# Routing pieces of VectorE moved ahead of the reciprocal, and GpSimd's scatters moved between its additions

### What does this kernel compute?

```python
xn = _layernorm(x, axis=-1)
# attention
q, k, v = xn @ Wq + bq, xn @ Wk + bk, xn @ Wv + bv          # per head, DK = 64
scores = einsum('bhqd,bhkd->bhqk', q, k) / sqrt(dk)
attn = softmax(scores + mask, axis=2)
heads @ Wc + bc
# experts
logits = xt @ gate_w.T
scores = softmax(logits); biased = scores + gate_b
idx = top_k(biased, 2)[1]                                   # weights are scores at idx
h1 = xt @ w1[e].T + b1[e]; h3 = xt @ w3[e].T + b3[e]
a = swiglu(h1 * h3); y = a @ w2[e].T + b2[e]
routed = sum of weight * y over the two experts; shared = the same with sw1, sw3, sw2
x = x + attention + routed + shared
```

### What was edited?

VectorE's turn: the logit sums, the token statistics and the routing stand ahead of the reciprocal of the denominators, where they stood at the turn's end. The softmax of the gate and the first choice are in two turns, and the first slot rows have a turn of their own, so each half of the routing has more turns. The turns in which expert weights are transposed are others. GpSimd: the scatters of the second half are spread 1, 1, 2, 3 over the four turns of a sequence where they were 0, 1, 1, 5, start one turn later, and one of them is issued ahead of the second addition of a turn; those of the first half start a turn later, with 8 in turn 26.

```diff
-        w13_turns = (2, 3, 6, 7, 10, 11, 14, 15)
-        w2_turns = (18, 19)
-        max_at, first_at, second_at = (9, 22), (10, 23), (11, 24)
-        count_at, place_at, place_second_at = (12, 25), (13, 26), (14, 27)
+        w13_turns = (3, 6, 7, 10, 15, 19, 22, 23)
+        w2_turns = (26, 27)
+        max_at, softmax_at, first_at, second_at = (9, 22), (10, 23), (11, 24), (12, 25)
+        count_at, place_at, place_first_at, place_second_at = (12, 25), (13, 26), (14, 27), (15, 28)
...
         def scatters_at(h, k):
             if h == 0:
-                return (4 if k in group_turns or k == 26 else 6) if 14 <= k <= 26 else 0
-            return (0, 1, 1, 5)[k % DS] if k >= DS * FIRST_R else 0
+                return (4 if k in group_turns else 6 if k < 26 else 8) if 15 <= k <= 26 else 0
+            return (1, 1, 2, 3)[k % DS] if k >= DS * FIRST_R + 1 else 0
...
# GpSimd
-            def scatter_slots(h, k):
+            def scatter_slots(h, k, first, end):
 
                 n0 = sum(scatters_at(h, x) for x in range(k))
-                for n in range(n0, min(n0 + scatters_at(h, k), 2 * HT)):
+                for n in range(n0 + first, min(n0 + end, 2 * HT)):
...
                 for i in range(2):
                     if duo(k + 2).routed:
                         gather(duo(k + 2), i)
+                    if i == 1:
+                        scatter_slots(1, k, 0, min(1, scatters_at(1, k)))
                     if duo(k - 3).routed:
                         add_tile(duo(k - 3), i)
+                scatter_slots(1, k, 1, scatters_at(1, k))
                 if k % DS == 2 and k > DS:
                     add_seq(k // DS - 1)
-                for h in range(HALVES):
-                    scatter_slots(h, k)
+                scatter_slots(0, k, 0, scatters_at(0, k))
...
# VectorE
                 if u.there:
                     unit_clip(u)
+                if group_at(k - 1) is not None:
+                    sum_logits(group_at(k - 1))
+                g = stats_at(k)
+                if g is not None:
+                    ins = statistics(g)
+                    if g == GROUPS // 2 - 1:
+                        ins.then_inc(rstd_done, 1)
+                        add_eps(1)
+                if stats_at(k - 1) == GROUPS // 2 - 1:
+                    invert_std(1)
+                for h in range(HALVES):
+                    if k == max_at[h]:
+                        subtract_max(h)
+                    if k == softmax_at[h]:
+                        gate_softmax(h)
+                    if k == first_at[h]:
+                        choose_first(h)
+                    if k == second_at[h]:
+                        choose_second(h)
+                    if k == place_at[h]:
+                        place(h)
+                    if k == place_first_at[h]:
+                        place_first(h)
+                        assert steps_done[0] == RT_STEPS * h + RT_FIRST, steps_done[0]
+                    if k == place_second_at[h]:
+                        place_second(h)
                 invert_denom(k)
                 scale_values(k)
...
                 if at(w13_turns, k) is not None:
                     split_w13(at(w13_turns, k), p_o)
-                g = stats_at(k)
-                if g is not None:
-                    ins = statistics(g)
-                    if g == GROUPS // 2 - 1:
-                        ins.then_inc(rstd_done, 1)
-                        add_eps(1)
-                if stats_at(k - 1) == GROUPS // 2 - 1:
-                    invert_std(1)
-                if group_at(k - 1) is not None:
-                    sum_logits(group_at(k - 1))
-                for h in range(HALVES):
-                    if k == max_at[h]:
-                        subtract_max(h)
-                    if k == first_at[h]:
-                        gate_softmax(h)
-                        choose_first(h)
-                    if k == second_at[h]:
-                        choose_second(h)
-                    if k == place_at[h]:
-                        place(h)
-                        place_first(h)
-                        assert steps_done[0] == RT_STEPS * h + RT_FIRST, steps_done[0]
-                    if k == place_second_at[h]:
-                        place_second(h)
```

### Where does the old version spend its time?

The page is one execution under the profiler, slowest core; times in us unless marked ns, Lnnn a source line. Parts: engine busy times, 40 slices in busy tenths (PEclk is TensorE's granted clock), DMA queues, the critical chain, the costliest instruction groups (busy, mean ns, idle before and its releaser), DMA issues.

```text
span 1239.3 us, 29206 instructions
## 1 busy us (share of the span) xinstructions
PE 1133.6 (91%) x9216; PEld 975.3 (79%) x9216; DVE 740.2 (60%) x3358; ACT 865.9 (70%) x3118; POOL 586.3 (47%) x562
## 2 busy tenths in 40 slices
PE   3777987998799998999989999999999999999996
PEld 2666766777688887787878888888888888888885
DVE  6454476446666665555556566666666666666662
ACT  2446555655587786777777778787878787787874
POOL 2110313657245666566666555445444445444432
PEclk9788898998899999999999999999999999999998
DMA  9354330320112222221222222232222222222213
GB/s 241 112 167 139 99 96 12 110 74 27 25 25 27 32 36 31 33 36 25 37 31 33 41 42 31 30 102 40 40 35 38 36 35 27 33 38 38 39 17 84
DMA packets 91296, 68.00 MB, mean 55 GB/s; under 512 B 17822, under 2 KB 84819, under 8 KB 91004
## 3 DMA queue, kind: packets, MB, share of 16 engines
q0 software_dynamic: 38208, 23.38, 15.3%
q1 hardware_dynamic: 44620, 38.57, 10.4%
q10 hardware_dynamic: 8320, 4.19, 1.3%
HBM read 39.45 MB, written 35.01 MB: 60 GB/s over the span
## 4 chain that ended last, share of the span: by engine, by line
PE 58%; DMA 13%; issue 8%; ACT 7%; POOL 7%; DVE 6%; SPq 1%; POOLq 0%; ACTq 0%; DVEq 0%
DMA sum_dram<-yu,slots 11%; PE p_o L902 9%; PE p_sa L847 6%; PE p_acc L916 6%; ACT probs L654 4%; PE p_v L748 4%; PE p_h L748 4%; POOL slots_dram L534 3%; PE p_v L750 3%; PE p_sk L852 3%; PE p_v L749 3%; PE p_h L750 3%; PE p_h L749 3%; PE p_qk L748 2%; PE p_sb L847 2%
## 5 line engine op out<-in xcount | busy, mean ns | idle before, releaser
L654 ACT ACTIVATE probs<-masked_s,neg_max 128x256 f32<-128x256 f32 (+1 forms) x1024 | 451.9, 447 | 29.5 <-DVE neg_max L1215 29.4
L558 POOL DMA_INDIRECT sum_dram<-yu,slots x144 | 231.0, 1604 | 277.7 <-DMA sum_dram<-yu,slots 142.9
L642 ACT ACTIVATE qk<-p_qk 128x512 f32<-128x512 f32 x128 | 76.5, 597 | 276.8 <-PE p_qk L750 276.8
L1244 DVE TENSOR_TENSOR hgl<-p_h,h 128x256 f32<-128x256 f32 x208 | 88.3, 425 | 260.9 <-ACT h L674 260.9
L902 PE MATMUL p_o<-probs,vs 128*64 128x256 f32 (+1 forms) x2048 | 195.9, 333 | 3.1 <-DVE vs L1233 3.1
L654 ACT ACTIVATION_READ_ACCUMULATOR probs<-masked_s,neg_max 128x1 f32 x1024 | 198.2, 194 | 0.0
L852 PE MATMUL p_sk<-qk 64*128 64x128 f32 x1024 | 176.2, 294 | 0.0
L902 PEld LDWEIGHTS p_o<-probs,vs 128*64 128x64 f32 x2048 | 127.3, 137 | 58.7 <-DVE vs L1233 3.7
L545 POOL DMA_INDIRECT xu<-xn_dram,slots x144 | 143.2, 995 | 60.4 <-issue 39.9
L847 PE MATMUL p_sa<-qk 64*128 64x256 f32 x512 | 152.0, 419 | 3.6 <-issue 3.6
L852 PEld LDWEIGHTS p_sk<-qk 64*128 64x128 f32 x1024 | 149.6, 196 | 5.9
(11 more groups left out here) (197 smaller groups left out, 2807.9 us busy)
## 6 DMA issues: line engine op xcount, KB each, us to landing
xnT_dram<-xnT SPq DMA_DIRECT2D x32, 256.0 KB, 2.5
xT<-xnT_dram SPq DMA_DIRECT2D x30, 256.0 KB, 2.7
xg<-in_L_attn_source SPq DMA_DIRECT2D x16, 256.0 KB, 3.2
xs<-in_L_attn_source ACTq DMA_DIRECT2D x8, 512.0 KB, 6.2
xn_dram<-xg SPq DMA_DIRECT2D x16, 256.0 KB, 3.6
sum_dram<-yout POOLq DMA_DIRECT2D x32, 128.0 KB
xu<-xn_dram,slots POOLq DMA_INDIRECT x144
sum_dram<-yu,slots POOLq DMA_INDIRECT x144
```

The source lines that it names most:

```text
L558: pool.indirect_dma_start(out=sum_dram[:, :], out_offset=bass.IndirectOffsetOnAxis(ap=slots[:, 2 * u.r + i, 0:1].bitcast(U32), axis=0), in ...
L654: ins = act.activation(probs[:, k % 2, x, hh, cols], masked_s[:, x, hh, cols], ACT.Exp, bias=neg_max[:, x, hh, kt:kt + 1], scale=-1.0, acc ...
L1244: dve.tensor_tensor(hgl[:, i, :], p_h[:, 0:2 * P], h3[:, i, :], ALU.mult).then_inc(hgl_done, 1)
```

### How long did it take before?

| what | value |
|---|---|
| median of 3 runs | 1238.7 us (1232.6 to 1239.75) |
| profiled execution, its own time | 1241.34 us |
| its span | 1239.3 us |
| TensorE matmul busy (PE) | 1133.6 us, 91% |
| VectorE busy (DVE) | 740.2 us, 60% |
| ScalarE busy (ACT) | 865.9 us, 70% |
| GpSimd busy (POOL) | 586.3 us, 47% |
| PE busy, granted clock, 90 to 160 us | 58.96 of 70 us, 0.90 |
| PE busy, granted clock, 160 to 230 us | 57.25 of 70 us, 0.90 |
| PE busy, granted clock, 230 to 300 us | 59.78 of 70 us, 0.99 |
| PE busy, granted clock, 300 to 370 us | 61.89 of 70 us, 0.91 |
| PE busy, granted clock, 520 to 600 us | 73.09 of 80 us, 1.00 |
| PE busy, granted clock, 800 to 1100 us | 300 of 300 us, 1.00 |

### Did it help?

The kernel now needs 6.2% less time.

The changed kernel takes 1161.07 us (median of 4 runs, 1159.17 to 1163.94) against 1239.0 us, a ratio of 0.9384 with a 95% interval of 0.9346 to 0.9421. 78 us are gone where 26 were forecast.

The account below looks back on a forecast made before the run. TensorE was taken to bound the kernel from 700 us on, so gains come earlier: 10 + 3 + 3 + 10 = 26 us off 1238.7 gives 1213 us, range 1199 to 1231.

Parts of the forecast that it names:

- Where the change can win: TensorE is busy without a break from 700 us on, so the change can only win earlier, where TensorE idles.
- Logit sums: TensorE's 19.0 us of waits ahead of the transposes of xn: moving the sums ahead of the reciprocal saves 3 us.
- Routing in pieces: Routing pieces on VectorE fill its wait for ScalarE's exponentials: 10 us saved in the second half, 3 us in the first.
- The feared stall of the counting matmul: In the slower case, the counting matmul stalls TensorE for both second choices, 8 us.
- Weight turns: The moved turns in which expert weights are transposed even out: 0 us.
- GpSimd's scatters: Between 430 and 700 us TensorE waits 14.1 us for gathered rows; spreading the scatters saves 10 us of it.
- The way to slower: Pieces delay reciprocal and values, counting matmul stalls (8 us), first gathers late (5 us), nothing won: 1252 us; slower 0.04.

### Why was the prediction wrong?

The main cause of the measured outcome is the logit sum, an instruction of 0.2 us on VectorE, which stood last in VectorE's turn (one of the 128 steps of the kernel's loop) while TensorE waited for it. Moved ahead of the reciprocal alone it took the kernel from 1239.6 to 1207.2 us, 32 us; put back alone in the changed kernel, with the subtraction of the maximum that reads it, it cost 33 us (1194.1 against 1161.1 us).

- **Where the change can win.** The prediction said that TensorE is busy without a break from 700 us on and that only earlier turns can give. This held: turns 70 to 127 take 501.0 us before and after.
- **Logit sums: the step that failed.** The prediction read that TensorE waited 19.0 us in eight turns ahead of the transposes of xn, and took 3 us of it for moving the sums ahead. The runs show 32 us, and 36 us with the statistics moved as well. Three things were missed. The wait was only one leg of a loop: sum, transposes of the next group into the same bank, the next turn's scores behind them in TensorE's order, the masks that wait for the scores. VectorE's waits on that last leg were another 11.9 us from 43 to 145 us and fell to 0.3 us with the sums moved alone. The statistics of turns 0 to 4, 2.3 us each, stood in the same tail and had no term of their own. And TensorE, idle so often, ran slower: its granted clock from 43 to 90 us was 0.79 of full speed, between the levels of 1.2 and 2.4 GHz, and 0.93 with the sums moved alone. Over the whole kernel it was busy for 8.4 us less with the sums moved alone and for 24.6 us less in the changed kernel, with the same matmuls.
- **Why the order of two queues does this.** The Trainium skill, in "PSUM — Partial Sum Buffer", section "Engine vs sequencer instructions", says that VectorE's queue is strictly first in, first out and that matmuls start and complete in program order. The trace agrees: the transposes started 0.1 us after the sum's end, and the scores, which need nothing of them, only behind them.
- **Routing in pieces.** The prediction took 10 us for the second half and 3 us for the first. With the routing alone put back the kernel took 1180.4 us, 19 us more: 9.2 us in turns 22 to 28, as forecast, and 8.4 us in turns 9 to 21. The first half was undervalued, and the reason that the prediction gave does not hold: it said that in these turns VectorE waits for TensorE as well, so that the blocks cost less. Its costly blocks lengthen turns 11, 12, 14 and 15, and there, in the kernel before, VectorE did not wait for TensorE's scores; it waited for ScalarE's exponentials in each. Turn 14, behind the placing, took 12.6 us as its twin in the second half took 12.5; moving the logit sums alone left it at 12.6 us, and the changed kernel takes 6.75 us. The feared stall of the counting matmul came once, for 4.8 us. Turn 13, in which it lies, grew from 7.5 to 10.2 us, while turn 12, which now holds the second choice, went from 12.1 to 10.4 us and turn 11 from 13.3 to 10.2 us.
- **Weight turns.** Taken as 0. With the old turns the kernel took 1163.0 us against 1161.1 us, at ratios of 0.9386 and 0.9384: held, as far as intervals of 4 us to either side can tell.
- **GpSimd's scatters.** The mechanism held, the size did not: 10 us were taken of 14.1 us of TensorE's waits for gathered rows, and GpSimd's part for the second half alone gave 20 us (1219.5 us). The better measure was at hand: turns 44 to 69 took 249.1 us, and 227.6 us once the gathers come in time. TensorE's waits in that stretch were 14.1 us for rows and 3.3 us at the scores behind them; where the last 4 us were is open. The Trainium skill, in "Perfetto Trace Analysis", section "DMA Instruction — SWDGE (GPSIMD)", says that the reported end of such an instruction is that of generating descriptors and not of the data. The trace agrees: an addition showed 1.6 us and the next one waited 1.6 us more for it, room in which a scatter of 1.0 us, with the 0.3 us ahead of it, went free.
- **The way to slower.** The prediction feared that the pieces delay the scaled values, that the counting matmul stalls for both second choices (8 us), and that eight scatters in one turn make the first gathers late (5 us). TensorE's waits for scaled values grew from 3.1 to 11.5 us in the whole kernel, the stall came once with 4.8 us and once with 0.2 us, and from 60 to 700 us TensorE had no wait for gathered rows. The gains were larger by far.

By the medians the parts add up: 36 us for sums and statistics, 20 for GpSimd's second half, 19 for the routing and 2 for the weights are 77 of 78 us. So close a fit is in part luck, as the intervals of these runs are 4 to 7 us to either side. The parts aren't quite independent either: the sums moved alone shortened turns 44 to 69 by 5.5 us, a stretch that GpSimd's part brings to its floor by itself. The scatters of the first half, which start a turn later, weren't tried alone.

### What carries over to other kernels?

Take one instruction that runs once in each turn and list the distances of its starts: it shows at once which turns are too long (14.4 us against 7.0 here) and by how much in all. Where an idle engine is followed by work that writes a buffer, look for the last reader of that buffer, even if the profile says "issue"; follow what stands behind it in the queue back to the start, and price the loop, not the one wait. In an in-order engine the release that another engine needs goes first, however small, and long work goes where the engine waits anyway.

### What did the runs show of the hardware?

The effect of short idle times on TensorE's granted clock was larger than expected. The kernel before, in three microseconds around the moment (58.26 us) at which TensorE took up work again after 4.84 us of idle time (stretch, length, busy times, granted clock, DMA share, GB/s):

```profile
57.00:60.00 3.00, 1.74 (x9) 1.45 (x11) 1.12 (x11) 0.00 (x0) 0.00 (x0) 0.50 0.00 0
```

The clock had been 1.00 from 51 to 55 us and was at 0.50 by 57 us, before the work began again. The changed kernel with the sums put back shows both outcomes, at two places where the same four transposes follow idle time, with the stretch around the second:

```profile
55.19 1.09 PE L796 MATMUL p_h<-ident,xg 128*128 128x128 f32 x4 [2.68 <-issue]
67.83 0.63 PE L796 MATMUL p_h<-ident,xg 128*128 128x128 f32 x4 [1.48 <-issue]
```

```profile
66.00:70.00 4.00, 2.52 (x25) 2.02 (x23) 1.36 (x4) 0.64 (x4) 0.00 (x0) 1.00 0.39 116
```

After 2.68 us of idle time the transposes took 1.09 us, and the granted clock from 56 to 60 us was 0.50, the level of 1.2 GHz. After 1.48 us they took 0.63 us at 1.00, 2.4 GHz. Over the stretch from 43 to 90 us the clock was 0.79 before, 0.93 with the sums moved alone and 0.98 in the changed kernel.
